# Row transposes of x and of the attention output on TensorE, and a new order of the work on all engines

## The diff under test

The two transposes by DMA (`xa` to `xt`, `os_` to `ou`) are taken out of the queue of SyncE. TensorE transposes the same rows instead, nine blocks of 128x128 f16 for `xt` and nine for `ou` in each unit, into the KQ banks and the TP banks, and ScalarE copies them to SBUF with four copies per unit (`rows_copy`). The order of the lists of TensorE, VectorE, ScalarE and GpSimd within a step is new, and the second copy of the turned shifted q goes from ScalarE to VectorE. The math, the number of score tiles and the MLP stage stay the same. In the lists of `step` below, the lines removed are left out and so are parts of the lists of ScalarE and GpSimd.

```diff
-            def turn_rows(src, dst, s_done):
-                sp.dma_start_transpose(dst[:, :, :, :].rearrange("p c t n -> p (c t) n"),
-                                       src[:, :, :].rearrange("p c n -> p (c n)")).then_inc(s_done, 16)
-            def turn_x(n):
-                if later(n, 1):
-                    released(s_vmm, at(plus(n, -1), 2, 2))
-                released(s_xlo, at(n, 2, 2))
-                turn_rows(xa, xt, s_xt[par(n)])
-            def turn_o(n):
-                if later(n, 1):
-                    released(s_ype, at(plus(n, -1), 2, 2))
-                released(s_olo, at(n, 2, 2))
-                turn_rows(os_, ou, s_ou[par(n)])
             def step(n, K):
                 if K[2]:
                     load_unit(plus(n, 2), K[2])
-                if K[-1]:
-                    turn_o(plus(n, -1))
-                if K[2]:
-                    turn_x(plus(n, 2))
                 if K[-1]:
                     store_unit(plus(n, -1), K[-1])
...
                 pe.wait_ge(s_tokin[u], at_parity(n, 32))
                 if later(n, TOK_LEAD):
-                    pe.wait_ge(s_on, at(plus(n, -TOK_LEAD), C, 2))
+                    pe.wait_ge(s_ou[1], at(plus(n, -TOK_LEAD), 1, 1))
                 for t in range(2):
                     last = mm(TP[1][0:IMG_END, 0:D], patches[u][:, t, :], tokw[:, t, :], start=t == 0, stop=t == 1)
                 last.then_inc(s_tokmm, 1)
             def qk_product(n, k, c):
-                if c == 0:
-                    pe.wait_ge(s_xt[par(n)], at_parity(n, 16))
                 if c < 2:
-                    if later(n, 1):
-                        pe.wait_ge(s_qt[c], at(plus(n, -1), 1, 1))
+                    pe.wait_ge(s_xt[c], at(n, 1, 1))
                 else:
                     pe.wait_ge(s_qk, at(n, C, 1))
...
+            def transposes_rows(src, bank_to, i):
+                for m, c in enumerate(((0, 1), (2,))[i]):
+                    for t in range(3):
+                        last = tr(half(bank_to)[:, (3 * m + t) * P:(3 * m + t + 1) * P],
+                                  src[:, c, t * P:(t + 1) * P], idh[:, :])
+                return last
+            def x_transposes(n, i):
+                pe.wait_ge(s_xlo, at(n, 2, 2))
+                if later(n, 1):
+                    pe.wait_ge(s_qt[i], at(plus(n, -1), 1, 1))
+                transposes_rows(xa, KQ[i], i).then_inc(s_xtpe[i], 1)
+            def ou_transposes(n, i):
+                pe.wait_ge(s_olo, at(n, 2, 2))
+                transposes_rows(os_, TP[i], i).then_inc(s_oupe[i], 1)
...
                 pe.wait_ge(s_ml, at(n, 1, 1))
                 if later(n, 1):
-                    pe.wait_ge(s_on, at(plus(n, -1), C, C - b))
+                    pe.wait_ge(s_ou[b], at(plus(n, -1), 1, 1))
...
             def proj(n, k, nearer, follows, chunks):
                 first = chunks[0] == 0
                 if first:
-                    pe.wait_ge(s_ou[par(n)], at_parity(n, 16))
+                    pe.wait_ge(s_ou[0], at(n, 1, 1))
+                else:
+                    pe.wait_ge(s_ou[1], at(n, 1, 1))
                 if nearer:
...
             def step(n, K):
...
                 if K[2]:
                     tok(plus(n, 2), K[2])
+                if K[1]:
+                    v_product(plus(n, 1), K[1], (2,))
+                if K[0]:
+                    exp_scores(plus(n, 0), (0, 1))
                     shift_transposes(plus(n, 0), 1, K[2])
                 if K[-1]:
                     proj(plus(n, -1), K[-1], K[0], K[1], (0, 1))
                 if K[0]:
+                    exp_scores(plus(n, 0), (3,))
                     exp_scores(plus(n, 0), (2,))
                 if K[-1]:
                     proj(plus(n, -1), K[-1], K[0], K[1], (2,))
                 if K[0]:
                     exp_scores(plus(n, 0), (5,))
                 if K[1]:
+                    k_transposes(plus(n, 1), 0)
                 if K[0]:
                     exp_scores(plus(n, 0), (4,))
                     pv_text(plus(n, 0), 0)
+                if K[1]:
+                    k_transposes(plus(n, 1), 1)
+                if K[0]:
+                    exp_scores(plus(n, 0), (6,))
+                if K[1]:
+                    q_transposes(plus(n, 1), 0)
+                if K[0]:
                     exp_scores(plus(n, 0), (7,))
                 if K[1]:
+                    q_transposes(plus(n, 1), 1)
+                if K[0]:
+                    exp_scores(plus(n, 0), (8,))
+                if K[1]:
+                    max_scores(plus(n, 1), (0,))
+                if K[0]:
+                    exp_scores(plus(n, 0), (9,))
+                    pv_text(plus(n, 0), 1)
+                if K[1]:
+                    max_scores(plus(n, 1), (2,))
+                if K[0]:
+                    exp_scores(plus(n, 0), (10,))
+                if K[1]:
                     max_scores(plus(n, 1), (1,))
+                if K[0]:
+                    exp_scores(plus(n, 0), (11,))
+                if K[1]:
+                    max_scores(plus(n, 1), (4,))
+                if K[2]:
+                    x_transposes(plus(n, 2), 0)
                 if K[1]:
                     max_scores(plus(n, 1), (3,))
+                if K[2]:
+                    x_transposes(plus(n, 2), 1)
+                if K[0]:
+                    pv_images(plus(n, 0))
+                if K[1]:
+                    max_scores(plus(n, 1), (6,))
+                    max_scores(plus(n, 1), (5,))
                 if K[2]:
                     qk_product(plus(n, 2), K[2], 0)
                 if K[0]:
+                    o_transposes(plus(n, 0), 0)
+                if K[1]:
+                    max_scores(plus(n, 1), (7,))
+                if K[0]:
+                    o_transposes(plus(n, 0), 1)
+                if K[1]:
+                    max_scores(plus(n, 1), (8,))
+                if K[0]:
+                    o_transposes(plus(n, 0), 2)
                 if K[2]:
                     qk_product(plus(n, 2), K[2], 1)
                 if K[1]:
+                    max_scores(plus(n, 1), (9,))
                 if K[2]:
                     qk_product(plus(n, 2), K[2], 2)
                 if K[1]:
+                    max_scores(plus(n, 1), (11,))
                     max_scores(plus(n, 1), (10,))
+                if K[0]:
+                    ou_transposes(plus(n, 0), 0)
                 if K[2]:
                     v_product(plus(n, 2), K[2], (0, 1))
                 if K[0]:
+                    ou_transposes(plus(n, 0), 1)
+                if K[1]:
+                    shift_transposes(plus(n, 1), 0, None)
...
+            def rows_copy(n, dst, src, s_pe, s_done, s_read, i):
+                c0, cn = ((0, 2), (2, 1))[i]
+                if later(n, 1):
+                    act.wait_ge(s_read, at(plus(n, -1), 2, 2))
+                act.wait_ge(s_pe[i], at(n, 1, 1))
+                nc.scalar.activation(dst[:, c0:c0 + cn, :, :].rearrange("p c t n -> p (c t n)"),
+                                     half(src[i])[:, 0:3 * cn * P], ACT.Copy).then_inc(s_done[i], 1)
...
             def step(n, K):
                 if K[-1]:
+                    o_copy(plus(n, -1), 0)
+                    o_copy(plus(n, -1), 1)
+                if K[1]:
+                    rows_copy(plus(n, 1), xt, KQ, s_xtpe, s_xt, s_vmm, 1)
+                    qk_copy(plus(n, 1), 0)
+                if K[-1]:
+                    o_high(plus(n, -1))
+                if K[1]:
+                    qk_copy(plus(n, 1), 1)
                     qk_copy(plus(n, 1), 2)
                     qk_square(plus(n, 1), K[1])
                 if K[-1]:
+                    rows_copy(plus(n, -1), ou, TP, s_oupe, s_ou, s_ype, 0)
                 if K[1]:
                     head_log(plus(n, 1), K[1])
                     head_power(plus(n, 1), K[1])
+                    v_copy(plus(n, 1), (0, 1))
                 if K[-1]:
+                    rows_copy(plus(n, -1), ou, TP, s_oupe, s_ou, s_ype, 1)
                 if K[2]:
                     tok_copy(plus(n, 2), K[2])
+                if K[1]:
+                    v_copy(plus(n, 1), (2,))
...
             def step(n, K):
+                if K[0]:
+                    heads_copy(plus(n, 0), qT, TP, s_qmpe, s_qm, 0)
                 if K[2]:
                     x_stats(plus(n, 2), K[2])
                 if K[0]:
+                    heads_copy(plus(n, 0), qT, TP, s_qmpe, s_qm, 1)
                 if K[1]:
                     k_low(plus(n, 1))
                 if K[-1]:
                     adds(plus(n, -1), (0,))
                     adds(plus(n, -1), (1,))
+                if K[1]:
+                    heads_copy(plus(n, 1), kT, KQ, s_ktpe, s_kt, 0)
+                    q_low(plus(n, 1))
+                if K[2]:
+                    x_norm(plus(n, 2))
+                if K[-1]:
                     adds(plus(n, -1), (2,))
                 if K[1]:
                     heads_copy(plus(n, 1), qT, KQ, s_qtpe, s_qt, 0)
```

(117 more changed lines are left out.)

28 lines of the change are left out of this document (removed).

## What the kernel has to compute

```python
h = jnp.concatenate([einsum('bnk,ok->bno', patches(x), W), txt], axis=1)      # 64 x 164 x 192
# attention, with a layer norm of q and of k per head
xn = _layernorm(_layernorm(h), ln_g, ln_b)
q, k, v = heads_of(xn @ W_qkv + b_qkv)
q, k = _layernorm(q, qn_g, qn_b), _layernorm(k, kn_g, kn_b)
h = h + softmax(q @ k.T * SCALE) @ v @ W_proj + b_proj
# ffn block: attention without q/k norms (first 32 sequences: all heads; last 32: three
# nested sizes, weighted by gumbel_weights), then an MLP of width 768 with gelu
x = h + attn_branch(_ln(_layernorm(h)))
h = h + x + mlp_branch(_ln(x))
```

## The kernel as it stood

| | before |
|---|---|
| time, median of 3 runs | 2448.73 us (2441.76 to 2451.88) |
| profiled execution, its own time | 2435.38 us |
| its span | 2433.6 us |
| TensorE busy (matmul) | 2109.0 us, 87% |
| VectorE busy | 1651.8 us, 68% |
| ScalarE busy | 1317.9 us, 54% |
| GpSimd busy | 960.2 us, 39% |
| mean granted TensorE clock | 0.886 of full speed |

### Profiler output for the unedited kernel

One profiled execution on the slowest core, in us unless ns is written; L12 is line 12 of the kernel. 1 busy time (PEld: TensorE's weight loads), 2 busy tenths in 40 slices (PEclk: granted clock), 3 DMA queues, 4 the chain that ended last, 5 costly groups with the idle time before them and its releaser, 6 DMA issues. The chain is left out here.

```text
span 2433.6 us, 69154 instructions
## 1 busy us (share of the span) xinstructions
PE 2109.0 (87%) x25808; PEld 1447.4 (59%) x25808; DVE 1651.8 (68%) x3831; ACT 1317.9 (54%) x2530; POOL 960.2 (39%) x954
## 2 busy tenths in 40 slices
PE   4389998999999998999999899999989677878888
PEld 3256565666666665655565566556555456667777
DVE  5667577777777777666565666656565366679998
ACT  0155466666666666555454555545454343457776
POOL 1234344434443344232222333322232155567775
PEclk9889699999999999888797888878787688999999
DMA  2011111221112111221111111211111112211110
GB/s 87 20 31 41 41 39 39 47 50 39 39 44 54 39 39 44 50 42 43 39 39 39 42 47 46 46 39 39 39 39 34 38 55 58 62 56 46 50 41 26
DMA packets 208133, 106.20 MB, mean 44 GB/s; under 512 B 158240, under 2 KB 195104, under 8 KB 207904
## 3 DMA queue, kind: packets, MB, share of 16 engines
q1 hardware_dynamic: 208032, 104.82, 17.2%
HBM read 40.09 MB, written 26.94 MB: 28 GB/s over the span
## 5 line engine op out<-in xcount | busy, mean ns | idle before, releaser
L1106 DVE TENSOR_REDUCE negmax<-bank 128x3 f32<-128x492 f32 (+1 forms) x768 | 499.6, 667 | 338.7 <-PE bank L1408 338.4
L765 ACT ACTIVATE probs<-bank 128x492 f32<-128x492 f32 (+1 forms) x768 | 430.0, 578 | 259.2 <-PE bank L1408 258.7
L1408 PE MATMUL bank<-qT,kT 64*128 64x164 f16 (+3 forms) x3072 | 367.1, 260 | 45.6 <-DVE qT L1099 41.7
L1408 PE MATMUL bank<-kT,qT 64*128 64x164 f16 (+3 forms) x3072 | 338.1, 247 | 4.4 <-DVE negmax L1106 3.5
L1408 PEld LDWEIGHTS bank<-qT,kT 64*128 64x128 f16 (+3 forms) x3072 | 181.5, 104 | 163.4 <-issue 81.9
L1408 PEld LDWEIGHTS bank<-kT,qT 64*128 64x128 f16 (+3 forms) x3072 | 167.8, 100 | 159.3 <-issue 88.3
L1630 PE MATMUL bank<-w_fc,probs 128*128 128x192 f16 (+5 forms) x3456 | 232.3, 226 | 29.0 <-DVE outb L1240 15.3
L1630 PEld LDWEIGHTS bank<-w_fc,probs 128*128 128x128 f16 (+1 forms) x3456 | 216.9, 104 | 46.4 <-DVE outb L1240 16.2
L556 POOL TENSOR_TENSOR os_<-on,os_ 128x192 f16<-128x192 f32 x64 | 35.2, 550 | 530.4 <-ACT os_ L784 530.4
L859 ACT ACTIVATE gT<-bank,b_fc 128x328 f32<-128x328 f32 x384 | 183.8, 536 | 97.9 <-PE bank L1609 76.2
L682 ACT ACTIVATE qk<-bank 128x384 f32<-128x384 f32 x192 | 94.1, 490 | 216.8 <-PE bank L1322 216.8
(11 more groups left out here) (209 smaller groups left out, 4211.0 us busy)
## 6 DMA issues: line engine op xcount, KB each, us to landing
h_scratch<-outb SPq DMA_DIRECT2D x32, 288.0 KB, 2.2
hin<-h_scratch SPq DMA_DIRECT2D x32, 288.0 KB, 2.7
x_scratch<-outb SPq DMA_DIRECT2D x32, 288.0 KB, 2.1
hin<-in_txt SPq DMA_DIRECT2D x32, 192.0 KB, 2.4
oT<-x_scratch SPq DMA_DIRECT2D x32, 192.0 KB
qk<-h_scratch SPq DMA_DIRECT2D x32, 192.0 KB
out<-outb SPq DMA_DIRECT2D x32, 192.0 KB
patches<-in_patches SPq DMA_DIRECT2D x32, 100.0 KB, 2.1
```

The source lines that it names most:

```text
L765: nc.scalar.activation(probs[0:rows, c, heads_of(g), :], SE[t % 2][0:rows, 0:HG * SEQ].rearrange("p (h s) -> p h s", h=HG), ACT.Exp).then_ ...
L1106: V.tensor_reduce(out=negmax[par(n)][0:rows, c, heads_of(g)], in_=SM[t % 2][0:rows, 0:HG * SEQ].rearrange("p (h s) -> p h s", h=HG), op=AL ...
L1408: last = mm(bank_of[t % 2][q:q + m, cols], lhs[r:r + BLK, h // 2, o:o + m], rhs[r:r + BLK, h // 2, SEQ * b:SEQ * (b + 1)], start=True, sto ...
```

## Forecast, written ahead of the run

The prediction took TensorE to bound the attention stages. It added about 108 us of transposes and edges to 2449 us and took off 80 us of waits, about 2475 us; it forecast 2470 us, range 2405 to 2540.

## Timing with the edit

New time over old: 0.9559, so faster.

The changed kernel takes 2337.84 us (median of four runs, 2335.59 to 2342.63) against 2445.84 us (also of four; the first three gave 2448.73): ratio 0.9559, 95% interval 0.9531 to 0.9588. It is 4.4% faster; I had forecast 2470 us.

The account below looks back on a forecast made before the run.

Parts of the forecast that it names:

- about 108 us for new TensorE work: On TensorE: 18 transposes a unit, 83 us over 64 units, plus edges of four new groups, 25 us.
- 80 us for shorter waits: TensorE's waits for the shifted q and its copy: 120 us before, 40 us left, so 80 us won.
- The transposes are hidden, their removal gives 0.1 us a step: Transposes by DMA: TensorE waited only 7.3 us for them in all, so removal gives about 0.1 us a step.
- 18 transposes cost 1.3 us, and four new edges 0.1 us each: TensorE, each unit: 18 transposes at 0.072 us, 83 us over 64 units; edges of four new groups, 25 us in all.
- The new order fills the hole, 40 us of 120 stay: Between last maximum and shifted q: `os_` transposes, v product, `tok`, two score tiles fill TensorE's wait; 80 us won.
- VectorE does head_sums ahead of shift in kind A, so part of the wait stays: VectorE, kind A: `head_sums` ahead of `shift`, `head_norm` ahead of the shifted q's copy, keep part of the wait.
- The way to the other side: Strongest contrary case: transposes fall wholly into holes, nearly all 123 us of waits go, edges cost nothing; about 2409 us.

Follow-up runs that it names:

- the two runs of the new order with DMA transposes: Changed kernel with both transposes by DMA again, 2383.59 us; the same with 8 + 8 useless matmuls where the changed kernel transposes `os_`, 2377.86 us.

## Afterwards

### Why the prediction was wrong

**The main cause, which the forecast left out.** I forecast 2470 us, slower, as 2449 us plus about 108 us for new TensorE work minus 80 us for shorter waits; the kernel took 2337.84 us against 2445.84 us. The sum had no term for the granted clock. Before, TensorE waited 1.37 us and then 0.79 us in each step of kinds L and S, and the clock fell to half behind it, 9.5 us of a 28.6 us step; in kind A 4.8 of 27.8 us. The mean clock was 0.886. In the changed kernel L and S have no time at half clock, A has 2.9 us, and the mean is 0.955; the step of L and S fell from 28.6 to 24.4 us, that of A rose from 27.8 to 29.0 us. That the clock is a cause and not a companion is shown by the kernel before with 26 useless TensorE instructions a step put in and at the wait: 2303.28 us with matmuls, 2298.57 us with transposes, 5.5% and 5.3% faster with more work. The trace showed it before the result: the clock row had 7s and 8s all over the second half of the attention, and the busy times I worked from were of a stretch of kind A alone, where the mean clock was 0.91.

What half clock costs can be worked out from the run with useless transposes: in L and S the step fell by 2.95 us, of which 1.10 us is less idle time, while some 1.5 us of work was added (20 transposes take about 1.1 us to feed, 1.28 us with the way through the array; 26 about 1.5). So 9.4 us less at half clock gave about 3.3 us, 0.36 us each. The same sum for kind A gives 0.40 (a step 1.81 us shorter, 1.42 us less idle time, 4.7 us less at half clock). By 0.36 the changed kernel got some 3.4 us a step back in L and S, about 0.7 us in A, and 130 us in all (146 us by 0.40). This is an estimate, since the order differs too.

The Trainium skill, TensorE: Matmul & The Clock Gate, Part 1, has the rule: a gate passes all or half of the pulses of 2.4 GHz, depending on how busy TensorE was of late. The trace agrees as far as it goes: 1.00 and 0.50 are the only levels that last longer than the change between them, and in the kernel before the clock fell behind the waits in every step looked at.

**"The transposes are hidden, their removal gives 0.1 us a step."** Right for the wait in the kernel before (7.3 us). But in the new order DMA would not have been hidden: with both transposes by DMA again TensorE waited 34.6 us for `xt`, and the kernel took 2383.59 us (0.979 of the kernel before), 46 us more than with 18 transposes a unit on TensorE (0.956). Not all of that is this wait: the wait for the shifted q and the time at half clock grew too.

**"18 transposes cost 1.3 us, and four new edges 0.1 us each."** The first half was right: the four groups of transposes held TensorE 0.34, 0.28, 0.44 and 0.27 us until the next group, 1.33 us a step, edges included. So the edges cost next to nothing beyond what the 0.072 us for each transpose already held: 85 us in all in place of 108.

**"The new order fills the hole, 40 us of 120 stay."** The mechanism was right for L and S, where the wait for the shifted q is gone. The v product and the transposes of `os_` both take part: with the v product moved behind the turn the wait was 0.93 us again, with the transposes taken out 0.47 us. (`tok` and the two score tiles, which I had named too, stand behind the first turn of the shifted q in the new list, so they cannot fill this wait.) The size was wrong for A: there the wait grew from about 1.3 to 2.5 us a step, and between 120 and 1720 us the wait for q written and copied is 90.9 us, not 40. Idle time fell 1.8 us a step in L and S and grew 1.2 us in A, 18 us less in sum over 64 units.

**"VectorE does head_sums ahead of shift in kind A, so part of the wait stays."** The place was right, the reason only half. With shift ahead of head_sums the wait in kind A stayed, about 2.4 us, because GpSimd's multiplication by the gains (2.61 us) holds whichever two-input VectorE instruction meets it: head_variance lasts 1.37 us in the changed kernel against 0.32 us before, and the shift 2.75 us with the swap. And the kernel got slower, 2388.23 us, because the head sums came later, ScalarE's copy of `ou` behind them too, and TensorE waited 56.0 us for it.

**The way to the other side** (2409 us if nearly all waits go at no cost) rested on waits too, and was 70 us too high for the same reason.

What stays open: with 0.36 us for the price of the clock, the changed kernel needs about 0.4 us a step less in L and S, and 0.6 us less in A, than idle time, transposes and the clock add up to; with 0.40 us nothing is left in L and S, but still 0.5 us in A. About half the gain came with the order alone (2383.59 us with DMA). In L and S that run has 1.1 us a step at half clock and steps of 25.0 us, so there the order by itself brought most of what the clock gave; its four falls in 25 steps stand at the wait for `xt`, which the transposes on TensorE take away. How much of the order's gain is closer packing and how much the clock was not separated. Moving the gains away from the shift was not tried.

### What to carry to other kernels

Read the granted clock by stage before summing durations: where it is below full, a wait of TensorE can cost its own length and a stretch of slow work behind it. In this kernel a place where TensorE waited about 2 us in every step was worth over 5%, and even useless work there paid for itself; useful work moved there, as the v product and the transposes of `os_` are, is the better filler. Before reordering VectorE, look at what GpSimd runs at the same time, and at which copies of ScalarE stand behind what is put off.

### What the runs showed of the hardware

- Transposes hold the clock up like matmuls: with 26 of them in and at the wait it was at half for 0.1 us a step, against 4.8 us (A) and 9.5 us (L, S) in the kernel before. The Trainium skill, TensorE: Matmul & The Clock Gate, Part 4, says that the full clock does not engage for transpose mode; here the measurement differs, and decides.
- The answer to idle time is not proportional. With one wait of 0.93 us a step (the v product moved, L and S) the clock stayed at 1.00; with waits of 1.37 and 0.79 us close together it fell in each of 25 steps, and with 1.37 and 0.37 us (kernel before, A) in each of 27; with a main wait of 2.5 us (changed kernel, A) it fell 18 times in 27, and with one of 3.5 us 27 times in 27. In the two runs of the new order with DMA transposes it fell five times at waits of only 0.41 to 0.44 us. So the longest wait alone does not say whether it falls; what else decides is not shown.
- A VectorE instruction with two SBUF inputs is held until a GpSimd multiplication that runs already is over: 0.30 us became 2.75 us beside one of 2.61 us, while a one-input reduction ran through in its usual 1.35 us. GpSimd held by VectorE was not seen in these rows. The Trainium skill, SBUF — State Buffer, "Who interferes with whom" and "SBUF: two separate sides", describes this as a port pair, shared by the two engines, that whichever starts first holds for its whole instruction; the trace agrees for the case in which GpSimd is first.
- With the DMA transposes the share of the DMA engines was 0.17 to 0.20 in L and S, without them 0.07 to 0.08; at 0.20, with the wait filled by useless transposes, the clock was still at 1.00.
